# Tables of their own for the last four steps, and first and last stacks loaded in two halves of the heads

## The diff under test

Step 2·NB and the three steps after it get tables of their own, so four steps have three new tables (the last two share one). In step 2·NB the last item's output (`LAST_PV`, `TOUT`, `DIVIDE`, `TBACK`, `Y`, `UPDATE`) comes ahead of most of the mix, and its transposes write `bank_a[1]` in place of `mt`. The projections of the last three mixes use `bank_a[0]`, `bank_b[0]`, `bank_a[0]`, the values no longer wait for their tanh, and ScalarE's relu and tanh are separate parts, the tanh of the last one being later. The first item of layer 0 and the last of layer 1 are loaded in 12 half loads, heads 0 to 7 and then 8 to 15, with a semaphore for the upper heads that `score_a` waits on where they begin.

```diff
     def table(self):
-        return 2 if self.g > 2 * NB else self.kind()
+        return self.kind() if self.g < 2 * NB else min(2 + self.g - 2 * NB, 4)
...
+        self.in_halves = NB - 1 if index else 0
...
-         M_MOVE_X=9, ROUND1=9, MOVE_BACK=10, M_ACT=10, ROUND2=11, F_RELU=11,
+         M_MOVE_X=9, ROUND1=9, MOVE_BACK=10, M_ACT=10, M_TANH=10, LATE_TANH=None, ROUND2=11, F_RELU=11,
...
-         M_STATS=0, M_MIXED=1, M_CENTRE=3, M_GATE=4, M_DELTA=0, M_RSTD=1, M_SQUARE=0, M_ACT=2, M_MOVE_X=4,
-         M_KR=1, M_V=2, M_TX=3, PV_AFTER=3),
+    dict(NOTHING, LAST_PV=0, M_V=1, TOUT=2, TBACK=3, Y=4, M_KR=5, M_TX=6,
+         M_STATS=0, M_MIXED=1, DIVIDE=2, M_GATE=3, M_CENTRE=4, UPDATE=5,
+         M_SQUARE=0, OUT=1, MOVE_BACK=2, M_ACT=3, M_TANH=4, M_MOVE_X=5, M_DELTA=1, M_RSTD=2),
+
+    dict(NOTHING, M_V=0, M_TX=1, M_KR=2, M_STATS=0, M_MIXED=1, M_CENTRE=2, M_GATE=3,
+         M_SQUARE=0, M_MOVE_X=1, M_ACT=2, M_TANH=3, M_DELTA=0, M_RSTD=1),
+
+    dict(NOTHING, M_KR=0, M_V=1, M_MIXED=0, M_GATE=1, M_SQUARE=0, M_ACT=1, LATE_TANH=1, M_DELTA=0),
...
         def out_bank(S):
-            return m0 if S.kind() == 0 or S.shares() else mt
-
-        def kr_bank(S):
-            return bank_a[0] if S.table() == 2 else mt
+            return bank_a[1] if S.g == 2 * NB else m0 if S.kind() == 0 or S.shares() else mt
+
+        def kr_bank(m):
+
+            return {NB - 3: bank_a[0], NB - 2: bank_b[0], NB - 1: bank_a[0]}.get(m.b, mt)
...
+            def load_heads(it, lo, hi, loaded):
+                for third in range(NPART):
+                    rows = slice(third * NPART * HD, (third + 1) * NPART * HD)
+                    cols = slice(lo * T, hi * T)
+                    sp.dma_start(qstack[rows, it.n, cols], stack_rows(it.n, 0, lo, hi)).then_inc(loaded, 16)
+                    sp.dma_start(kstack[rows, it.n, cols], stack_rows(it.n, NPART + third, lo, hi))\
+                        .then_inc(loaded, 16)
+
+            def wait_for_stacks(it):
+                sp.wait_ge(it.layer.sig.stacks_loaded, it.count(16 * NLOADS))
+                sp.sem_inc(apart, 1)
+                if it.b == it.layer.in_halves:
+                    sp.wait_ge(it.layer.sig.upper_loaded, 16 * NLOADS)
+                    sp.sem_inc(apart, 1)
...
                 last = it.before(1)
                 if last:
...
+                    wait_for_stacks(last)
+                load_heads(it, 0, H // 2 if halves else H, sig.stacks_loaded)
+                if halves:
+                    if old:
+                        sp.wait_ge(old.layer.sig.b_scored, old.count(old.layer.NBC))
+                        sp.sem_inc(apart, 1)
+                    load_heads(it, H // 2, H, sig.upper_loaded)
...
-            def m_activate(m, S):
+            def m_activate(m):
...
+            def m_take_tanh(m):
+                act.wait_ge(m_kr_in_psum, m.count())
...
+                    if p == at["LATE_TANH"] and S.mix(-4) and S.mix(-4).b == NB - 1:
+                        m_take_tanh(S.mix(-4))
...
                 qt, heads, keys = layer.a_chunks[c]
+                if it.b == layer.in_halves and qt == 0 and heads[0] == H // 2:
+                    pe.wait_ge(sig.upper_loaded, 16 * NLOADS)
...
+                elif S.g == 2 * NB:
+
+                    pe.wait_ge(sig.a_maxed, NB * it.layer.NA)
...
             def m_project_kr(m, S):
-                ps = kr_bank(S)
+                ps = kr_bank(m)
                 pe.wait_ge(m_mixed_ready, m.count(2))
-                if S.table() == 2:
+                if m.b == NB - 3:
 
                     pe.wait_ge(layers[1].sig.a_maxed, NB * layers[1].NA)
-                    pe.wait_ge(m_tanh_ready, m.before(1).count())
+                elif m.b == NB - 2:
+
+                    pe.wait_ge(layers[1].sig.exp_done, NB * layers[1].NBC)
+                elif m.b == NB - 1:
+
+                    pe.wait_ge(m_tanh_ready, NB - 2)
...
-                pe.wait_ge(m_tanh_ready, m.count())
+                if kr_bank(m) is mt:
+                    pe.wait_ge(m_tanh_ready, m.count())
```

More of the change, by code:

```diff
@@ L109, in __init__ @@
             sem("part_rounded"), sem("part_taken"), sem("parts_ready"))
-        self.parts_stored, self.stacks_loaded = sem("parts_stored"), sem("stacks_loaded")
+        self.parts_stored, self.stacks_loaded, self.upper_loaded = (
+            sem("parts_stored"), sem("stacks_loaded"), sem("upper_loaded"))
         self.v_in_psum, self.v_ready = sem("v_in_psum"), sem("v_ready")
@@ L157 @@
 FIRST_STEP, LAST_STEP = -5, 2 * NB + 3
+NOTHING = dict.fromkeys((
+    "TX", "TMAX", "F_GRAM", "LAST_PV", "F_TX", "QK", "F_LOSS", "TOUT", "F_UP", "TBACK", "F_H", "Y", "V", "F_DOWN",
+    "PV_AFTER", "M_KR", "M_TX", "M_V", "STATS", "F_MOMENTS", "CENTRE", "COSINES", "ROPE_SUM", "F_EXPERT", "DIVIDE",
+    "F_UPDATE", "F_STATS", "F_BIAS", "UPDATE", "F_CENTRE", "M_MIXED", "M_GATE", "M_CENTRE", "M_STATS", "F_HID",
+    "MOVE_X", "OUT", "F_MOVE_X", "MOVE_Q", "MOVE_K", "SWAP", "MOVE_MAX", "ROUND1", "ROUND2", "MOVE_BACK", "F_RELU",
+    "MOVE_V", "M_ACT", "M_TANH", "LATE_TANH", "M_SQUARE", "M_MOVE_X", "SPLIT", "RSTD", "BIAS", "SINES", "REST1",
+    "REST2", "F_RSTD", "M_RSTD", "M_DELTA"))
 AT = (
@@ L167 @@
          F_HID=0, MOVE_X=2, OUT=3, F_MOVE_X=4, MOVE_Q=5, MOVE_K=6, SWAP=5, MOVE_MAX=6, ROUND1=7, ROUND2=9, MOVE_BACK=10,
-         F_RELU=13, MOVE_V=14, M_ACT=None, M_SQUARE=None, M_MOVE_X=None,
+         F_RELU=13, MOVE_V=14, M_ACT=None, M_TANH=None, LATE_TANH=None, M_SQUARE=None, M_MOVE_X=None,
          SPLIT=0, RSTD=3, BIAS=12, SINES=6, REST1=8, REST2=10, F_RSTD=12, M_RSTD=None, M_DELTA=None),
@@ L338, in _, with stack_rows @@
         def _(sp):
-            def stack_rows(n, first):
+            def stack_rows(n, first, lo=0, hi=H):
                 ap = scratch[n, first, :, :]
-                return bass.AP(ap.tensor, ap.offset, [[H * T, NPART * HD], [1, H * T]])
+                return bass.AP(ap.tensor, ap.offset + lo * T, [[H * T, NPART * HD], [1, (hi - lo) * T]])
+            def load_heads(it, lo, hi, loaded):
[11 more added lines that the diff above has]
+                    sp.sem_inc(apart, 1)
             def load_stacks(it):
                 sig = it.layer.sig
+                halves = it.b == it.layer.in_halves
                 old = it.before(4)
-                if old:
+                if old and halves:
+                    sp.wait_ge(old.layer.sig.b_scored, old.count(old.layer.NBC, old.layer.NBC // 2))
+                    sp.sem_inc(apart, 1)
+                elif old:
                     sp.wait_ge(old.layer.sig.b_scored, old.count(old.layer.NBC))
@@ L400, in store_parts @@
                 if old:
-                    sp.wait_ge(old.layer.sig.stacks_loaded, old.count(16 * NLOADS))
-                    sp.sem_inc(apart, 1)
+                    wait_for_stacks(old)
                 for slot, first, count in ((0, 0, 2 * NPART), (2 * NPART, NPART, NPART - 1)):
@@ L724, in m_activate @@
                 act.wait_ge(m_kr_in_psum, m.count())
-                nc.scalar.activation(m_relu[:, :], kr_bank(S)[:, 0:T], ACT.Relu).then_inc(m_relu_ready, 1)
+                nc.scalar.activation(m_relu[:, :], kr_bank(m)[:, 0:T], ACT.Relu).then_inc(m_relu_ready, 1)
+            def m_take_tanh(m):
+                act.wait_ge(m_kr_in_psum, m.count())
                 if m.before(1):
                     act.wait_ge(m_gated_ready, m.before(1).count())
-                nc.scalar.activation(m_tanh[:, :], kr_bank(S)[:, T:2 * T], ACT.Tanh, scale=0.5).then_inc(m_tanh_ready, 1)
+                nc.scalar.activation(m_tanh[:, :], kr_bank(m)[:, T:2 * T], ACT.Tanh, scale=0.5).then_inc(m_tanh_ready, 1)
             def m_square(m):
@@ L763, in step @@
                     if p == at["M_ACT"] and S.mix(-3):
-                        m_activate(S.mix(-3), S)
+                        m_activate(S.mix(-3))
+                    if p == at["M_TANH"] and S.mix(-3):
+                        m_take_tanh(S.mix(-3))
                     if p == at["M_SQUARE"] and S.mix(-4):
                         m_square(S.mix(-4))
+                    if p == at["LATE_TANH"] and S.mix(-4) and S.mix(-4).b == NB - 1:
+                        m_take_tanh(S.mix(-4))
                     if p == at["M_MOVE_X"] and S.mix(-2):
```

## The computation

```python
x = L0_attn_x                                    # (32, 256, 128)
# 1. attention, 16 heads of 8, no mask, biases
qkv = ln(x) @ w_in.T + b_in
x = x + softmax(q @ k.T / sqrt(8)) @ v @ w_out.T + b_out
# 2. per sequence, the best of 8 small autoencoders picks an adapter
losses = mean((relu(ln(x) @ Wd1[e] + bd1[e]) @ Wd2[e] + bd2[e] - ln(x))**2)   # for each e
idx = argmin(losses)
x = x + ln(x) @ W_base + b_base + relu(ln(x) @ Wa_down[idx] + ba_down[idx]) @ Wa_up[idx] + ba_up[idx]
# 3. causal attention with rotary positions
x = x + softmax(causal(rope(q) @ rope(k).T / sqrt(8))) @ v @ W_proj
# 4. "the mix": token shift, gate, squared relu
xr, xk = mu_r * n + (1 - mu_r) * shifted(n), mu_k * n + (1 - mu_k) * shifted(n)     # n = ln(x)
x = x + sigmoid(xr @ W_r.T) * (relu(xk @ W_k.T)**2 @ W_v.T)
```

## Where the time went without the edit

| | |
|---|---|
| measured time | 1180.8 us (1180.73 to 1181.2) |
| profiled execution, own time | 1179.01 us |
| its span | 1177.3 us |
| TensorE busy | 1130.8 us (96%) |
| VectorE busy | 951.7 us (81%) |
| ScalarE busy | 815.6 us (69%) |
| GpSimd busy | 588.3 us (50%) |
| mean granted TensorE clock | 0.987 of full speed |

### Profiler output for the unedited kernel

One profiled execution on the slowest core, in us unless ns is written; L12 is line 12 of the kernel. 1 busy time (PEld: TensorE's weight loads), 2 busy tenths in 40 slices (PEclk: granted clock), 3 DMA queues, 4 the chain that ended last, 5 costly groups with the idle time before them and its releaser, 6 DMA issues. The chain is left out here.

```text
span 1177.3 us, 37307 instructions
## 1 busy us (share of the span) xinstructions
PE 1130.8 (96%) x13132; PEld 809.7 (69%) x13132; DVE 951.7 (81%) x2399; ACT 815.6 (69%) x1793; POOL 588.3 (50%) x1131
## 2 busy tenths in 40 slices
PE   3899999999999999999999999999999999999995
PEld 2456677677777767777666677777777777777664
DVE  4878888888888888888886778888889889898653
ACT  2278767777777777777677666777777777777572
POOL 4423233232323323233333666787787777777562
PEclk9899999999999999999999999999999999999897
DMA  5765443534334343443434334545445455554300
GB/s 146 217 154 142 104 103 87 117 88 104 97 91 112 87 111 84 104 102 87 108 78 106 80 96 97 124 118 122 118 116 126 112 129 128 122 121 117 91 17 18
DMA packets 113707, 126.06 MB, mean 107 GB/s; under 512 B 15697, under 2 KB 103922, under 8 KB 104306
## 3 DMA queue, kind: packets, MB, share of 16 engines
q1 hardware_dynamic: 113090, 123.41, 43.3%
q10 hardware_dynamic: 432, 0.27, 0.1%
HBM read 84.32 MB, written 37.75 MB: 104 GB/s over the span
## 5 line engine op out<-in xcount | busy, mean ns | idle before, releaser
L600 ACT ACTIVATE probs<-b 128x512 f32<-128x512 f32 x896 | 530.0, 597 | 276.0 <-PE b L1104 271.6
L790 DVE TENSOR_REDUCE negmax<-a 128x2 f32<-128x512 f32 (+1 forms) x896 | 599.9, 682 | 124.1 <-PE a L1081 116.3
L1081 PE MATMUL a<-kstack,qstack 72*128 72x256 bf16 (+1 forms) x2048 | 353.3, 265 | 13.8 <-DMA kstack<-parts_scratch 9.5
L1104 PE MATMUL b<-qstack,kstack 75*128 75x256 bf16 (+1 forms) x2048 | 345.3, 260 | 2.2 <-ACT probs L600 1.8
L1081 PEld LDWEIGHTS a<-kstack,qstack 72*128 72x128 bf16 x2048 | 174.7, 99 | 123.5 <-DVE negmax L790 48.8
L1127 PE MATMUL o<-probs,vpad 128*32 128x256 f32 (+1 forms) x4096 | 246.7, 358 | 2.1 <-POOL probs L468 2.1
L468 POOL TENSOR_SCALAR_AFFINE_SELECT probs<-probs 128x256 f32<-128x256 f32 (+1 forms) x384 | 184.4, 488 | 76.6 <-ACT probs L600 72.9
L1104 PEld LDWEIGHTS b<-qstack,kstack 75*128 75x128 bf16 x2048 | 182.6, 98 | 27.6 <-ACT probs L600 5.3
L479 POOL TENSOR_TENSOR resid<-qk,parts 128x512 f32<-128x512 f32 x64 | 76.6, 1196 | 188.8 <-ACT parts L649 188.5
L1127 PEld LDWEIGHTS o<-probs,vpad 128*32 128x32 f32 x4096 | 109.3, 109 | 81.0 <-issue 16.0
L1078 PE MATMUL a<-mask,ident_bf 128*128 128x256 bf16 (+1 forms) x384 | 120.2, 313 | 2.0 <-DMA kstack<-parts_scratch 1.9
(11 more groups left out here) (137 smaller groups left out, 1683.9 us busy)
## 6 DMA issues: line engine op xcount, KB each, us to landing
qstack<-parts_scratch SPq DMA_DIRECT2D x192, 192.0 KB
kstack<-parts_scratch SPq DMA_DIRECT2D x192, 192.0 KB
parts_scratch<-parts SPq DMA_DIRECT2D x64, 384.0 KB, 2.6
parts_scratch<-parts SPq DMA_DIRECT2D x64, 128.0 KB, 2.5
out_dram<-x_sb SPq DMA_DIRECT2D x32, 128.0 KB, 6.9
x_sb<-in_x_dram SPq DMA_DIRECT2D x7, 512.0 KB, 4.2
qstack<-maxT SPq DMA_DIRECT2D x64, 24.0 KB
w_late<-in_w_late_dram SPq DMA_DIRECT2D x2, 672.5 KB, 5.7
```

The lines of the kernel that those rows point to most:

```text
L600: nc.scalar.activation(probs[:, layer.probs_at(it.n, c), :], bank_b[c % 2][:, :], ACT.Exp)\
L790: nc.vector.tensor_reduce(out=negmax[:, it.n % 2, qt, heads[0]:heads[-1] + 1], in_=bank_a[c % 2][:, :].rearrange("p (h k) -> p h k", k=key ...
L1081: mm = nc.tensor.matmul(ps[:, i * keys:(i + 1) * keys], qstack[0:KROWS, it.n, h * T + qt * P:h * T + qt * P + P], kstack[0:KROWS, it.n, h ...
L1104: mm = nc.tensor.matmul(bank_b[c % 2][:, i * nq:(i + 1) * nq], kstack[0:KROWS + MROWS, it.n, h * T + kt * P:h * T + kt * P + P], qstack[0: ...
```

## A guess before measuring

TensorE was taken as nearly always at work inside the stream, so gains come only at both ends: 2.8 + 2.4 + 0.5 = 5.7 us off, giving 1175.0 us, between 1171.8 and 1178.3.

## Measured

Faster: a run takes 0.67% less time than it did.

In the first measurement the changed kernel took 1170.44 us (median of 8 runs, 1168.65 to 1178.23) against 1180.94 us before (8 runs, 1176.51 to 1182.44): a ratio of 0.9933, 95% interval 0.9916 to 0.9949. Measured once more, on 12 runs against 17 of before, it took 1173.12 us against 1178.49 us: 0.9952 (0.9933 to 0.9971). The ratios are estimates with their intervals, not the quotients of the two medians (0.9911 and 0.9954). The kernel is faster, by 5.4 to 10.5 us as the medians go; the runs of one kernel spread over 6 to 11 us, and the profiled execution of the changed kernel (1175.88 us) is one of its slower ones.

A forecast was written before the change was run, and what follows sets the result against it.

The forecast's parts named there:

- The first item in halves: Stream start: halved bytes bring the first score about 3.6 us sooner; item 1's unmoved load lets 2.8 us through.
- The estimate of 2 us for the latency: Item 0's load: about 2 of its 9.2 us are latency, so the halves land near 24.1 and 27.7 us.
- later items have loads ahead of their use: Stream after item 1: loads come before they are needed, so the start's shift of 2.8 us should reach the end.
- The last item's output first: Tail: shorter waits before the transposes, reciprocal and transpose back bring the update of x about 2.4 us sooner.
- 0.5 us more behind the update: Mix of the last three items: its own bank and late tanh pay for a new wait and perhaps 0.5 us more.
- The new wait that the prediction named: Mix of the last three items: GpSimd does one item's delta before the next one's spread; no separate size given.
- The halves of the very last item remove no wait: Last item's stacks: loading them in halves removes no wait; no gain counted in the sum.
- The strongest way to no gain: Later load takes up start's shift, moved projections lengthen mix's chain: stays near 1180 us; chance of within 0.2%: 0.10.

## Afterwards

### Why the prediction was right

The prediction was 1175.0 us, 5.8 us less than before, as a sum of 2.8 us at the start, 2.4 us for the last item's output and 0.5 us for the mix behind it. Measured were ratios of 0.9933 (0.9916 to 0.9949) and 0.9952 (0.9933 to 0.9971), that is 7.9 and 5.7 us of some 1180. The first median, 1170.44 us, lies below the stated range (1171.8 to 1178.3); the second, 1173.12 us, and both ratios times 1180.8 us (1172.9 and 1175.1 us) lie in it. Main cause: the two ends, where TensorE has to wait, got shorter. The change without the last item's halves, so with these two parts alone, measured 0.9958 (0.9941 to 0.9975), 5.0 us. With the first item loaded whole as well, the kernel is 4.0 us slower than that (2.0 to 6.1); with the first halves but the old tables, 4.1 us (1.4 to 6.8). So both ends pay; by the traces they pay 2.4 us (start) and 2.2 us or more (tail).

- **The first item in halves, 2.8 us let through: 2.4 us.** The prediction said that half the bytes let the first score start some 3.6 us sooner, that the four lower score chunks fill the time until the rest lands, and that item 1's load, which can't move, caps the lead. The first score came 3.86 us sooner (27.77 to 23.91 us), the upper heads were waited for 0.45 us, and item 1's stacks 1.14 us, a new wait; item 1's scores began at 38.07 us, where 38.3 was foreseen, in place of 41.21. Between two executions, one of either kernel, whose clock rose at nearly the same time the lead is 2.43 us at item 0's row of maxima and 2.45 us at 513 us: nothing took it up in layer 0. The estimate of 2 us for the latency fits: the first half was there 5.3 us after its first issue and the second 3.3 us later, which leaves 2.0 us (5.3 - 3.3) if both halves move at one rate. The prediction's reason for the rest, that later items have loads ahead of their use and the shift reaches the end, did not hold in layer 1: in the same pair TensorE waited 2.9 us for transfers from 713 to 1100 us against 0.5, and the lead of 2.44 us was a lag of 0.70 us at 1105 us. Other traces drifted there by -1.4 to +0.6 us, the kernel with the tables alone, which does the same work up to there as the one before, by -1.05. That the start's gain reaches the end is therefore shown by the times (the 4.0 us above), not by this pair of traces.
- **The last item's output first, 2.4 us: 2.27 us.** From the last exponential to the end of the update it went from 9.70 to 7.43 us, and it takes 6.98 to 6.99 us in the three other traces with the new tables. Each step came as foreseen: the reciprocal now follows the transposes at once (1154.39 to 1154.42 us), and the transpose back follows the weighing by 0.15 us in place of 1.05.
- **0.5 us more behind the update: none in that pair.** From there to the last addition it was 13.71 us and is 13.80. The new wait that the prediction named is there: GpSimd takes the spread of the last item 1.87 us after its moments are done, behind the delta of the item before. The late tanh and the banks pay for it at best; none of them was run alone. Over the tail as a whole, three traces with the new tables in which the clock halved take 21.0 to 21.2 us, three with the old ones 23.0 to 25.1 us; the means differ by 2.7 us. A fourth trace with the new tables takes 17.78 us, with the clock at full to the end; none with the old ones stayed full, so the 5 us between are not put down to the change.
- **"The halves of the very last item remove no wait": false in the reading, right in the price.** The kernel before does wait 1.91 us for them; the wait is booked on the matmul of the mask, which comes ahead of the score. But with the last item alone in halves the kernel measured 1.001 (0.9992 to 1.0029): the wait turned into one of 1.4 us for the row of maxima, whose transfer is issued behind twice as many loads.
- **The strongest way to no gain** did half occur, from a cause that it didn't name. In two of the three profiled executions with both ends changed the lead of the start was gone by item 2, the third, not to a later load but to TensorE's clock, which rose to full near 67.5 us and not near 58 to 61. Kernels with the same instructions up to there differed by 3.3 us through this. The same rise came early in the trace of before. That such chances, and the drift of layer 1, even out over the runs is not shown; the prediction reckoned with neither, and that its sum of 5.7 us agrees with a measured 5.7 is in part luck, the more so as 0.5 us of it was not there.

What stays open: the first measurement's 7.9 us are more than the ends add up to (some 4.6 to 5.1 us), the second's 5.7 us are not clearly so. Each part alone was inside the scatter: the tables 0.999 (0.9971 to 1.001), the first halves 0.9998 (0.9977 to 1.002). On top of each other each is worth some 4 us. That the parts help each other was not seen in a trace, and the times neither show nor rule it out: the halves of item 0 gain 2.6 us more with the tables than without, give or take 3.2 us.

### What to carry to other kernels

In a pipeline that runs in lockstep, an early lead reaches the end only as far as the second item's supply allows, so cost the second load before counting the first one's gain, and look for waits on transfers all along the stream behind it. In the drain, order the work by the chain that ends last, and look for what stands ahead of it on each engine and for shared accumulator banks. Where a kernel's runs spread by more than the change is worth, compare leads at the same instruction in two traces with the same clock; one pair of spans (here 3.1 us apart) says little.

### What was not expected of the hardware

The time at which TensorE's clock rises to its full 2.4 GHz varies from run to run though the work ahead is the same. In the changed kernel the engine is busy for 6.91 of the 8 us from 44 to 52 us and for all of the next 8, yet its score pairs take 0.63 us, at 1.2 GHz, up to 57.90 us in one trace and up to 64.61 us in another whose instructions there are the same, and 0.39 us after; the later rise cost 3.3 us. The granted-clock column reads 1.00 throughout in these traces, so the level is read from the durations: in the trace of before and in a second one of the change, pairs of 0.63 us go with a granted clock of 0.50 (52 to 56 us). The Trainium skill, in "TensorE: Matmul & The Clock Gate", section "Part 1: The HAM clock gate", says that the slow beginning is run-variable; in this the traces agree, by those 3.3 us of 1,175.

The clock also fell in mid-stream once, to half for 1112 to 1116 us and beyond, behind a wait of 1.91 us, while waits of 1.6, 1.5 and 1.4 us (the last one for the row of maxima) about the same place in other traces left it at full. The two items around it took 31.70 us between their rows of maxima (1105.04 to 1136.74 us), against 28.41 us in the kernel with the new tables alone, whose stacks are loaded in the same way: 3.3 us, of which the longer wait is 0.3, and as much as either end of the change is worth.

And the stream repeats itself in one layer but not in the other. From 92 to 695 us the seven traces keep their distances from each other to some 0.05 us, row of maxima by row of maxima; from 713 to 1105 us their distances from the kernel before shift by -3.14 to +0.64 us, though the granted clock reads 1.00 in all of them. The shifts go with TensorE's waits for transfers in that stretch, from none to 2.9 us.
